# Two graph layers on one core: another prologue chain, a reordered first block, and stores awaited after the branch

### What does this kernel compute?

```python
def reference(x, adj, L0_gnn_a, L1_gnn_w1, L1_gnn_w2, L1_gnn_w3, L1_gnn_bias):
    h = jnp.maximum(_layernorm(x, axis=-1), 0.0)
    h1 = h @ a[:d]; h2 = h @ a[d:]
    e = leaky_relu(h1 + h2.T, negative_slope=0.01)
    attention = softmax(where(adj > 0, e, NEG_BIG), axis=1)
    x = x + attention @ h
    h = jnp.maximum(_layernorm(x, axis=-1), 0.0)
    o1 = (adj == 1) @ (h @ w1); o2 = (adj == 2) @ (h @ w2); o3 = (adj == 3) @ (h @ w3)
    x = x + o1 + o2 + o3 + bias
    return x
```

### What does the change do?

- Which score groups VectorE computes, in what order, and when ScalarE copies the transposed groups, are other than before. VectorE's last dot product stands behind the takes of all scores but the last.
- The extreme score over all rows is the least of the negated scores; its transposition by TensorE comes out on all partitions, so that the second product that spread it, and its copy, are gone. One exponential makes both rank factors. The copy of the standard deviations into `h` is ScalarE's.
- The first masks read the row of ranks in PSUM; ScalarE copies it out behind them.
- In units 0 to 2 the products go by source tile, with those of the low parts last; the low parts are made between the masks.
- The back weights are made after unit 6 (before: 1), the row of ranks is copied and stored at unit 5 (before: copied at unit 2), the mean's products run in units 8 to 31 (before: 1 to 31), and the fetch of the second block's row stands behind all of `weigh_values`.
- The last check of the half s = 1 is split in four, one with every second chunk.
- The wait for the stores of the output stands behind the branch.

```diff
+ROW_AT, BACK_AT, MEAN_AT = 5, 6, 8
...
-BY_DVE = (3, 5, 7, 9, 12, 15)
+BY_DVE = (3, 6, 9, 12, 14, 15)
...
-PE_RUNS = [(0, 2), (4, 4), (6, 6), (8, 8), (10, 11), (13, 13), (14, 14)]
+PE_RUNS = [(0, 2), (4, 5), (7, 8), (10, 11), (13, 13)]
 PIECES = [(0, 4), (4, 8)] + [(c * LC, (c + 1) * LC) for c in range(1, NLC)]
-DVE_ORDER = [("stats", 0), ("stats", 1), ("stats", 2), ("stats", 3), ("stats", 4), ("dot", 3), ("stats", 5), ("dot", 5),
-             ("stats", 6), ("dot", 7), ("stats", 7), ("stats", 8), ("dot", 9), ("dot", 12)]
-COPY_LAG = 3
+DVE_ORDER = [("stats", 0), ("stats", 1), ("stats", 2), ("stats", 3), ("stats", 4), ("dot", 3), ("stats", 5), ("stats", 6),
+             ("dot", 6), ("stats", 7), ("dot", 9), ("stats", 8), ("dot", 12), ("dot", 14)]
+COPY_AFTER = {1: 0, 2: 1, 3: 2, 6: 4, 7: 5, 9: 7, 10: 8, 12: 10, 13: 11, 15: 13}
...
-BUSY = (3, 1, 6, 2)
+BUSY = (6, 4, 2)
...
-                    if n == 0:
+                    if n == ROW_AT:
                         sp.wait_ge(rowed, 2)
                         sp.dma_start(rise_row, row[:, :]).then_inc(rowed_out, 16)
...
                 def weigh_values(q):
+                    act.wait_ge(columned, 1)
                     act.wait_ge(scaled0, 1)
+                    act.sem_inc(act_step, 1)
                     for t in range(PARTS[q].start, PARTS[q].stop):
                         nc.scalar.activation(ef[:, t, 0, :], h[:, t, :], ACT.Copy, scale=srcs[:, t:t + 1]
                                              ).then_inc(headed, 1)
...
-                    if k - COPY_LAG in BY_PE:
-                        transfer(k - COPY_LAG)
+                    if k in COPY_AFTER:
+                        transfer(COPY_AFTER[k])
                 act.wait_ge(biased0, 1)
                 nc.scalar.activation(std0[:, :], var0[:, :], ACT.Sqrt).then_inc(rooted0, 1)
-                for k in range(NCH - COPY_LAG, NCH):
-                    if k in BY_PE:
-                        transfer(k)
+                act.wait_ge(rooted0, 1)
+                nc.scalar.activation(h[:, :, D], std0[:, :], ACT.Copy).then_inc(columned, 1)
                 act.wait_ge(warmed, 2)
                 nc.scalar.activation(warm[:, :], warm[:, :], ACT.Exp).then_inc(warmed, 1)
                 act.wait_ge(bounded, 1)
-                nc.scalar.activation(src[:, :], off[:, :], ACT.Exp).then_inc(exped, 1)
-                nc.scalar.activation(grown[:, 1, :], off[:, :], ACT.Exp, scale=SLOPE - 1.0).then_inc(exped, 1)
-                act.wait_ge(bounded, 2)
-                nc.scalar.activation(grown[:, 0, :], srise[:, :], ACT.Exp, scale=1.0 - SLOPE).then_inc(exped, 1)
+                nc.scalar.activation(grown[:, :, :], away0[:, :, :], ACT.Exp, scale=1.0 - SLOPE).then_inc(exped, 1)
+                nc.scalar.activation(src[:, :], away0[:, 1, :], ACT.Exp, scale=-1.0).then_inc(exped, 1)
                 weigh_values(0)
                 for k in range(2):
                     act.wait_ge(risen, k + 1)
+                    act.wait_ge(masks_ready if k else half_ready, 1)
+                    act.sem_inc(act_step, 1)
                     nc.scalar.activation(rise[:, 0, k * 512:(k + 1) * 512], bank[:, 4 + k, :], ACT.Copy
                                          ).then_inc(rise_out, 1)
                 fetch(0)
...
                 for q in range(1, len(PARTS)):
                     weigh_values(q)
-                    if q == 3:
-                        rise_for(1)
+                rise_for(1)
                 for i in range(1, NB):
                     if i > 1:
                         partial(i - 1)
@@ -1047,7 +1048,6 @@
                     for c in range(NCK):
                         act.wait_ge(summed, r * NCK + c + 1)
                         act.dma_start(ot[1 - r][:, c], rows[:, c, :, :]).then_inc(stored, 16)
-                act.wait_ge(stored, 2 * NCK * 16)
...
                     for jj in range(2):
                         j = 2 * p + jj
-                        if n == 0 and jj == 0:
+                        if n == 0:
                             for k in range(2):
                                 at = slice(k * 512, (k + 1) * 512)
-                                dve.wait_ge(rise_out, k + 1)
+                                dve.wait_ge(rise_out if jj else risen, k + 1)
                                 nc.vector.scalar_tensor_tensor(
-                                    out=both[:, 0, 0, at, :].rearrange("p w k -> p (w k)").bitcast(F32),
-                                    in0=rise[:, 0, at], scalar=ranks[:, 1, j:j + 1], in1=a8[:, 0, at].bitcast(U8),
+                                    out=both[:, 0, jj, at, :].rearrange("p w k -> p (w k)").bitcast(F32),
+                                    in0=rise[:, 0, at] if jj else bank[:, 4 + k, :], scalar=ranks[:, 1, j:j + 1],
+                                    in1=a8[:, 0, jj * WB + k * 512:jj * WB + (k + 1) * 512].bitcast(U8),
                                     op0=ALU.max, op1=ALU.mult).then_inc(masks_ready if k else half_ready, 1)
+                            if jj == 0:
+                                value_tails(0)
                             continue
                         nc.vector.scalar_tensor_tensor(
                             out=both[:, n % MASKS, jj, :, :].rearrange("p w k -> p (w k)").bitcast(F32),
                             in0=rise[:, i % 2, :], scalar=ranks[:, 1, j:j + 1],
                             in1=a8[:, n % KEPT, jj * WB:(jj + 1) * WB].bitcast(U8),
                             op0=ALU.max, op1=ALU.mult).then_inc(masks_ready, 1)
+                        if n < 3 and jj == 0:
+                            value_tails(n)
...
-                def check_again(f):
+                def check_again(f, first=0, last=None):
...
-                    for at, i in enumerate(each):
+                    for at, i in list(enumerate(each))[first:last]:
...
-                dot(NCH - 1)
                 dve.wait_ge(rooted0, 1)
                 nc.vector.reciprocal(rstd0[:, :], std0[:, :]).then_inc(inverted0, 1)
-                nc.vector.tensor_copy(h[:, :, D], std0[:, :]).then_inc(columned, 1)
                 dve.wait_ge(scored, NPE - 1)
                 for first, last in PE_RUNS[:-1]:
                     take(first, last)
+                dot(NCH - 1)
                 dve.wait_ge(scored, NPE)
                 take(*PE_RUNS[-1])
                 dve.wait_ge(taken, len(PE_RUNS))
                 dve.wait_ge(dotted, len(BY_DVE))
                 dve.wait_ge(inverted0, 1)
                 dve.sem_inc(dve_step, 1)
-                nc.vector.tensor_tensor(hc[:, :, :], raw[:, :, :], rstd0[:, :].unsqueeze(1).to_broadcast([P, 2, NT]),
-                                        ALU.mult).then_inc(ended0, 1)
+                nc.vector.scalar_tensor_tensor(out=nh2, in0=raw[:, 1, :], scalar=-1.0, in1=rstd0[:, :],
+                                               op0=ALU.mult, op1=ALU.mult).then_inc(ended0, 1)
                 dve.wait_ge(ended0, 1)
-                nc.vector.reduce_max(most[:, :], h2c, AX).then_inc(ended0, 1)
+                nc.vector.tensor_reduce(least[:, :], nh2, AX, ALU.min).then_inc(ended0, 1)
+                nc.vector.tensor_tensor(h1c, raw[:, 0, :], rstd0[:, :], ALU.mult).then_inc(ended0, 1)
+                dve.wait_ge(w_in, 16)
+                nc.vector.reduce_max(ends[:, 0:1], wt[:, :], AX).then_inc(ended, 1)
                 dve.wait_ge(crossed, 1)
-                nc.vector.reduce_max(rowmax[:, :], bank[0:1, 6, 0:P], AX).then_inc(ended0, 1)
-                dve.wait_ge(spread, 1)
-                nc.vector.tensor_copy(top0[:, :], bank[:, 7, 0:1]).then_inc(topped0, 1)
+                nc.vector.tensor_reduce(bottom0[:, :], bank[:, 6, 0:P], AX, ALU.min).then_inc(topped0, 1)
                 dve.wait_ge(topped0, 1)
-                nc.vector.tensor_scalar(off[:, :], h2c, top0[:, 0:1], -SPREAD, ALU.subtract,
-                                        ALU.max).then_inc(bounded, 1)
-                nc.vector.tensor_scalar(srise[:, :], h1c, top0[:, 0:1], SPREAD, ALU.add, ALU.min).then_inc(bounded, 1)
+                dve.wait_ge(ended0, 3)
+                nc.vector.tensor_scalar(away0[:, :, :], hc[:, :, :], bottom0[:, 0:1], SPREAD, ALU.subtract,
+                                        ALU.min).then_inc(bounded, 1)
+                nc.vector.tensor_scalar(wneg[:, :], wt[:, :], -1.0, None, ALU.mult).then_inc(ended, 1)
                 dve.wait_ge(exped, 1)
-                dve.wait_ge(columned, 1)
-                nc.vector.scalar_tensor_tensor(out=srcs[:, :], in0=src[:, :], scalar=SCALE, in1=rstd0[:, :],
-                                               op0=ALU.mult, op1=ALU.mult).then_inc(scaled0, 1)
-                dve.wait_ge(exped, 3)
                 nc.vector.tensor_scalar(lifted[:, :, :], grown[:, :, :], 1.0, LIFT, ALU.max, ALU.mult).then_inc(paired, 1)
                 dve.wait_ge(paired, 1)
                 nc.vector.tensor_scalar(head[:, :, :].bitcast(I32), lifted[:, :, :].bitcast(I32), TOP_BITS, None,
@@ -1355,21 +1344,21 @@
```

(114 more changed lines are left out.)

### Where does the old version spend its time?

How to read it: one execution, slowest core, us unless ns; L and a number is a source line. 1 busy time by engine, 2 the same in 40 slices (tenths; PEclk the granted TensorE clock), 3 DMA queues, 4 the chain that set the end, 5 groups by cost and what they waited for, 6 DMA issues and landing times.

```text
span 1236.9 us, 33861 instructions
## 1 busy us (share of the span) xinstructions
PE 1205.5 (97%) x14866; PEld 957.2 (77%) x14866; DVE 909.2 (74%) x1281; ACT 166.1 (13%) x562; POOL 145.0 (12%) x271
## 2 busy tenths in 40 slices
PE   6899999999999999999999999999999999999997
PEld 5799999989989988888888888888788545444443
DVE  9899998897897888778877777778676563563332
ACT  7490030020021002002100110001100100000000
POOL 3211111111111111111111111100000000000000
PEclk9999999999999999999999999999999999999999
DMA  9999999999999999999999999831100664954402
GB/s 190 117 179 166 177 174 174 177 184 175 166 185 154 150 156 155 149 137 158 143 134 126 151 128 106 75 43 36 37 36 2 233 244 132 376 190 146 177 18 70
DMA packets 105864, 177.07 MB, mean 143 GB/s; under 512 B 8608, under 2 KB 41568, under 8 KB 105712
## 3 DMA queue, kind: packets, MB, share of 16 engines
q0 software_dynamic: 38944, 75.06, 56.2%
q1 hardware_dynamic: 39520, 79.74, 18.9%
q10 hardware_dynamic: 27248, 20.06, 5.4%
HBM read 326.31 MB, written 49.84 MB: 304 GB/s over the span
## 4 chain that ended last, share of the span: by engine, by line
PE 77%; DVE 2%; issue 0%; ACT 0%; DVEq 0%
PE fp_bank L1519 19%; PE fp_bank L1491 15%; PE fp_bank L1460 14%; PE fp_bank L1464 14%; PE fp_bank L1462 14%; DVE fp_seen L1149 1%; PE fp_bank L1509 1%; PE fp_bank L1545 1%; PE fp_bank L1501 0%; DVE fp_both L1129 0%; DVE fp_ef L1424 0%; DVE fp_xin L1176 0%; ACT fp_values L947 0%; DVE fp_ef L1429 0%; DVEq L1148 0%
## 5 line engine op out<-in xcount | busy, mean ns | idle before, releaser
L1129 DVE SCALAR_TENSOR_TENSOR fp_both<-fp_rise,fp_pair,fp_a 128x1024 f32<-128x1024 f32 x511 | 629.7, 1282 | 159.1 <-issue 158.6
L1460 PE MATMUL fp_bank<-fp_ef,fp_both 128*128 128x129 f16 x4096 | 704.3, 220 | 8.5 <-DVE fp_both L1129 5.6
L1464 PE MATMUL fp_bank<-fp_ef,fp_both 128*128 128x129 f16 x4096 | 704.3, 220 | 0.0
L1462 PE MATMUL fp_bank<-fp_ef,fp_both 128*128 128x129 f16 x4096 | 704.3, 220 | 0.0
L1460 PEld LDWEIGHTS fp_bank<-fp_ef,fp_both 128*128 128x128 f16 x4096 | 400.8, 98 | 23.4 <-issue 9.9
L1462 PEld LDWEIGHTS fp_bank<-fp_ef,fp_both 128*128 128x128 f16 x4096 | 400.7, 98 | 13.2
L1464 PEld LDWEIGHTS fp_bank<-fp_ef,fp_both 128*128 128x128 f16 x4096 | 400.8, 98 | 0.0
L1066 POOL DMA_DIRECT2D fp_a<-in_adjG x256 | 135.4, 532 | 670.5 <-DMA fp_a<-in_adjG 329.6
L1491 PE MATMUL fp_bank<-fp_a,fp_values 128*128 128x512 fp8e4 x896 | 211.7, 379 | 0.0
L1519 PE MATMUL fp_bank<-fp_a,fp_values 128*128 128x512 fp8e4 x832 | 183.2, 379 | 0.0
L1519 PEld LDWEIGHTS fp_bank<-fp_a,fp_values 128*128 128x128 f16 x832 | 81.4, 98 | 94.3
(11 more groups left out here) (125 smaller groups left out, 433.3 us busy)
## 6 DMA issues: line engine op xcount, KB each, us to landing
fp_a<-in_adjG POOLq DMA_DIRECT2D x256, 256.0 KB, 36.0
a_scratch<-fp_a SPq DMA_DIRECT2D x144, 256.0 KB, 25.8
fp_a<-a_scratch SPq DMA_DIRECT2D x52, 512.0 KB, 6.0
fp_both<-a_scratch SPq DMA_DIRECT2D x20, 512.0 KB, 6.6
fp_xin<-in_x ACTq DMA_DIRECT2D x8, 512.0 KB, 27.3
x_scratch<-fp_xin ACTq DMA_DIRECT2D x8, 512.0 KB, 26.6
fp_ef<-x_scratch POOLq DMA_DIRECT2D x2, 2048.0 KB, 18.9
out<-fp_ef ACTq DMA_DIRECT2D x16, 256.0 KB, 2.3
```

The lines of the kernel that those rows point to most:

```text
L1129: nc.vector.scalar_tensor_tensor(out=both[:, n % MASKS, jj, :, :].rearrange("p w k -> p (w k)").bitcast(F32), in0=rise[:, i % 2, :], scala ...
L1460: nc.tensor.matmul(acc(i, t), hi, ef[:, j, 0, :], start=fresh, stop=False, skip_group_check=True)
L1462: nc.tensor.matmul(acc(i, t), hi, ef[:, j, 1, :], start=False, stop=False, skip_group_check=True)
L1464: last = nc.tensor.matmul(acc(i, t), lo, ef[:, j, 0, :], start=False, stop=False, skip_group_check=True)
```

### What were the times without the change?

| what | before |
|---|---|
| time, median of 3 (lowest to highest) | 1239.66 us (1238.9 to 1239.78) |
| profiled execution: its time, its span | 1238.48 us, 1236.9 us |
| busy share of the span: TensorE, VectorE, ScalarE | 97%, 74%, 13% |
| TensorE's granted clock | 0.998 |
| TensorE busy in 44 to 60 us | 12.11 us of 16 |
| TensorE busy in 68 to 72 us, in 90 to 130 us | 2.80 us of 4, 40.00 us of 40 |
| a store of 256 KB to `out`, issue to landing (median) | 2.3 us |

### What was expected?

TensorE, nearly never idle from about 70 to 1229 us, was taken to set the time by its masks' arrival, its work and what follows its last product. Terms -3.9, -1.4, +1.0, -2.5, -2.0 sum to -8.8: 1230.9 us, range 1228.2 to 1235.0.

### Did it help?

Change in run time: -0.61%.

| | before | after |
|---|---|---|
| time, median (lowest to highest, 4 runs each) | 1239.7 us (1238.9 to 1239.78) | 1232.19 us (1231.3 to 1233.96) |
| ratio to before, 95% interval | | 0.9939 (0.9923 to 0.9955) |
| profiled execution: time, span | 1238.48, 1236.9 us | 1232.3, 1230.6 us |

The kernel became 7.5 us faster by the medians. In the profiled pair, one execution of each, the span is 6.3 us shorter.

A forecast was written before the change was run, and what follows sets the result against it.

The forecast's parts named there:

- The hole at 1020 us: Middle: TensorE's 2.67 us hole while VectorE still checks is closed by four checks spread over the chunks: -2.5 us.
- First mask 3.9 us earlier: Start: scores about 2 us earlier and a shorter chain to the first mask, 40.7 instead of 44.61: -3.9 us.
- VectorE's wait of 1.44 us for ScalarE's values vanishes: Early units: with the second row's fetch last, ScalarE no longer stands still and VectorE's wait goes: -1.4 us.
- The back weights and the row give nothing: Early units: back weights and row copy stay ahead of the hole that holds VectorE's wait; no gain.
- The mean's products in full units: Early units: mean's products move from idle time to units where TensorE is full; six units' worth costs +1.0 us.
- What was gained by then reaches the end: Behind the first block: unspoken; the sum counts the early gains whole, with no term for a loss there.
- the feared rival: First block and reloads: TensorE waits on VectorE, moved checks delay reloads, all given back, 1242 us; slower 0.02.
- The stores behind the branch: End: of 7.3 us after VectorE's last cast, a store's landing of 2.3 now overlaps the branch: -2.0 us.

### Why was the prediction right, and where it was not?

The forecast was 1230.9 us (1228.2 to 1235.0), measured are 1232.19 us, 7.5 us faster instead of 8.8.

The main cause of the gain is that TensorE's idle time fell, at three places, while its busy time stayed (1205.7 us, 1205.5 before). Two of them are at the end. With the kernel before given only the last check split in four and the wait for the stores behind the branch, it took 1234.85 us against 1239.19, 4.3 us less. The third is the start: the first mask comes at 39.56 us instead of 44.61, and by the medians it brings the rest, some 3 us. With only the start changed, the kernel took 1238.18 us, 1.0 us less. The two parts alone thus sum to 5.3 of the 7.5 us. The missing 2.2 us can be noise, since the 95% intervals of the ratios are wide enough (0.9949 to 0.9974 for the end, 0.9974 to 0.9993 for the start, 0.9923 to 0.9955 for both). What the traces show for a real difference is the clock. The hole at 1020 us, in which TensorE waits for VectorE to end its checks and which the split check closes, costs 2.67 us, and 1.69 us more where the granted clock falls behind it. With only the start changed it fell there in the profiled execution, and the mean clock was at most 0.996 in all ten.

That the total came out so near is in part luck. In the profiled pair the pieces are 5.05 us at the first mask (forecast 3.9), then losses of 0.37 us up to the masks of unit 7 (forecast a gain of 1.4), 0.83 to the end of the first block (forecast 1.0) and 2.09 in the blocks behind it (in no term), and at the end 2.90 and 1.64 us (forecast 2.5 and 2.0). They add up to the 6.3 us of the spans. The first mask's surplus of 1.15 us hid most of the failed term.

Point by point:

- **First mask 3.9 us earlier.** Right in kind, too small: 5.05 us. The scores came 2.59 us earlier where 2 were forecast, and from the scores to the first mask it takes 4.09 us (35.47 to 39.56) instead of 6.55, 2.46 less where 1.9 were forecast. With the score groups dealt as before, and all else changed, the scores came 2.58 us later and the first mask 3.17, both counted from the moment at which VectorE had the third piece of x.
- **VectorE's wait of 1.44 us for ScalarE's values vanishes: -1.4. This step failed.** The step was that this wait goes and nothing takes its place. Its cause did go, ScalarE's stop of 8.52 us for the stored row, but a wait of 1.72 us stands elsewhere. The new chain makes the values' factors after the ranks, so that ScalarE starts weighing 0.5 us ahead of the first mask (39.06 against 39.56) and not 3.05 us (41.56 against 44.61). VectorE catches up with it sooner and waits at 50.08. From the first mask to unit 7's it took 23.54 us instead of 23.17: 0.37 lost where 1.4 were to be won. Unit 7's masks start 4.68 us earlier, not the 5.3 of the two terms.
- **The back weights and the row give nothing.** Right: with them, the mean's products and the row's fetch put back, the first block was 0.64 us shorter from its first mask to its sums, and the time was 1232.85 us, the same within its interval.
- **The mean's products in full units: +1.0.** Right: between unit 7 and the first block's sums (VectorE's copy of them, once the block is complete) the gain falls by 0.83 us (4.68 to 3.85). With the mean's products and the other moved work put back, that stretch took 80.85 us, against 82.52 in the changed kernel.
- **What was gained by then reaches the end. This unspoken step failed too.** At the hand-over from the first block of target rows to the second, VectorE finishes that block while TensorE runs out of masks; the hole is 2.47 us (1.95 before), and in the profiled execution the granted clock fell to 0.50, 1.2 GHz, behind it. The kernel before with only its end changed took 95.29 us from the first block's sums to the second's with such a fall, where before it took 93.65 without one: 1.64 us. With five filler products (their result is read by nobody) in the hole, the clock stayed at full there, and the kernel took 1230.94 us, 1.25 us less. So of the 2.09 us lost behind the first block, 1.64 are the clock (95.08 us for the second block, 93.44 with the filler). The Trainium skill says in TensorE: Matmul & The Clock Gate, Part 1: The HAM clock gate (the "warmup" mystery), that the array is throttled by default and released by activity, and that the number of slow products at a kernel's start differs from run to run of the same kernel. No run here tests the start; behind holes the traces show the like: holes of 1.96 and 2.47 us had a fall behind them, and holes of 1.95, 2.11 and 2.46 us at the same place had none.
- **The adjacency loads.** They stood in no term, and the traces show no cost of theirs in the changed kernel. VectorE waited for none between 240 and 350 us before and for 6.3 us after, but TensorE's own wait there was 0.5 us before and 0.3 after. The third block grew from 104.79 to 105.29 us, and took the same 105.29 with the filler, where VectorE waited 13.3 us for loads. A further gain met a limit: with the first block shortened by another 1.80 us, VectorE waited 13.0 us for loads, TensorE's wait rose to 1.6 us, the third block took 106.04 us, and the time was 1232.41 us, no better.
- **The hole at 1020 us: -2.5.** Right: from the last low parts of the values to the last cast it took 225.86 us (999.10 to 1224.96) instead of 228.76, 2.90 less. TensorE waited for VectorE 0.4 us in that stretch instead of 3.1, so the moved checks did not delay the reloads behind them, the feared rival.
- **The stores behind the branch: -2.0.** Right in kind, 1.64 us: from the last cast to the span's end 5.64 us instead of 7.28. A store's median time to landing is 2.3 us before and after. The Trainium skill, DMA: Bandwidth & Descriptors, Anatomy of one DMA — SWDGE (gpsimd) path, puts a fixed cost of about 2.0 us on a DMA issued by GpSimd, most of it the receipt of the write. The stores here are issued by ScalarE, so that figure is not theirs; their 2.3 us are of that size, and no run here shows how they are made up.

What stays open: the fall of the clock was prevented at one place only, so its share in the difference of the medians is not known to better than the spread of the runs. The split check and the wait behind the branch were not run apart; 2.90 and 1.64 us are readings of the trace. The products by source tile with the low parts last were not tried by themselves.

### What carries over to other kernels?

Follow a gain at the start along the trace by the same operation in every block. Here 5.05 us at the first mask were 3.85 at the end of the first block and 1.76 after a thousand microseconds, most of it lost to a slower clock behind a hole (1.64 us), to a new wait (0.37) and to work moved into full units (0.83). Where a wait is taken away by doing something earlier, look at what else starts later by it: the factors made behind the ranks gave back what the row's later fetch had won. Idle time near the end of the program was worth its full length here (2.90 and 1.64 us in the traces, 4.3 us of the time), and work that nobody waits for, like a check or a store's landing, can stand beside other work.

### What did the runs show of the hardware?

- A hole of 2 to 2.7 us in TensorE's work can be followed by about 3.4 us at half the granted clock, or not, in the same code. A fall stood behind holes of 1.96, 2.30, 2.47 (in three executions), 2.67, 2.68 and 2.70 us; none stood behind holes of 1.95, 2.11, 2.46, 2.67 (in two executions) and 2.68 us. Behind the hole at the hand-over it cost 1.64 us, behind the one at 1020 us 1.69 us. Where VectorE set the pace, it cost nothing: in the execution with the filler the clock also fell between 50 and 60 us (mean 0.83), and the first block still took 105.63 us from its first mask to its sums (106.06 after, at full clock).
- Five products of 128x512 at the hand-over were done in 1.24 us; in the prologue before, the same kind took 1.44 us for three and 2.74 us for six, at a clock shown as 1.00 in both places. Why is open; the price of a filler is to be read where it will stand.
- The third piece of x, 512 KB, was there for VectorE between 6.83 and 8.75 us in the traces. With the changed prologue the first mask came at 39.56 us where the piece was in use at 7.04, and at 40.92 where it came at 8.75, so the start moves by more than a microsecond from one execution to the next.
